# Stack transfers of the attention layers: destination partitions i, i+6, .., i+42 instead of 8i to 8i+7

## The edit

Transfer i of the six pairs (i from 0 to 5) writes its 8 rows to partitions i, i+6, .., i+42 instead of 8i to 8i+7, in q_stack and k_stack alike. Over the six pairs the same 48 partitions are filled. Their order within the contraction differs, and is the same in both stacks. Count, size, source, issue order, semaphores and readers of the transfers are as before.

```diff
@@ -933,8 +933,8 @@
                             if i == 4:
                                 sp.wait_ge(lo_ready, after(s, 2, 2))
-                            sp.dma_start(q_stack[8 * i:8 * i + 8, b, :, :], part[:, c, 0, :]).then_inc(stack_in[b], 16)
-                            sp.dma_start(k_stack[8 * i:8 * i + 8, b, :, :], part[:, d, 1, :]).then_inc(stack_in[b], 16)
+                            sp.dma_start(q_stack[i:i + 43:6, b, :, :], part[:, c, 0, :]).then_inc(stack_in[b], 16)
+                            sp.dma_start(k_stack[i:i + 43:6, b, :, :], part[:, d, 1, :]).then_inc(stack_in[b], 16)
```

## The computation

```python
q = proj(query, Wq, bq); k = proj(key, Wk, bk); v = proj(value, Wv, bv)   # (8, 16, 256, 8)
q = q * cos + _rotate_half(q) * sin
k = k * cos + _rotate_half(k) * sin
scores = jnp.einsum('bhqd,bhkd->bhqk', q, k) / math.sqrt(DK)
scores = jnp.where(mask, scores, jnp.float32(-1000000000.0))
p = jax.nn.softmax(scores, axis=-1)
x = jnp.einsum('bhqk,bhkd->bhqd', p, v)
return x.transpose(0, 2, 1, 3).reshape(b, s, d) @ Wo.T + bo
```

## Baseline

| what | before |
| --- | --- |
| time, median of 3 executions | 1888.33 us (1884.43 to 1894.84) |
| span of the profiled execution | 1887.1 us |
| TensorE busy (matmul) | 1463.2 us, 78% of the span |
| VectorE, ScalarE, GpSimd busy | 812.4, 682.4, 367.2 us |
| stack transfers | 288 of 64 KB: 96 + 96 in the cross layers, 48 + 48 in self |
| first fortieth of the span (loads from HBM) | DMA engines busy 0.4, 121 GB/s |
| TensorE idle before a first max matmul, released by a stack transfer | 22.3 us in 2 waits (cross0), 12.0 in 2 (self), 23.5 in 2 (cross1) |
| TensorE idle before a first exp matmul, released by peak_rows, cross1 | 43.8 us in 8 waits |
| the same, cross0 | in the rows below |

### Profiler output for the unedited kernel

One profiled execution on the slowest core, in us unless ns is written; L12 is line 12 of the kernel. 1 busy time (PEld: TensorE's weight loads), 2 busy tenths in 40 slices (PEclk: granted clock), 3 DMA queues, 4 the chain that ended last, 5 costly groups with the idle time before them and its releaser, 6 DMA issues. The chain is left out here.

```text
span 1887.1 us, 27059 instructions
## 1 busy us (share of the span) xinstructions
PE 1463.2 (78%) x9209; PEld 833.0 (44%) x9209; DVE 812.4 (43%) x2075; ACT 682.4 (36%) x1468; POOL 367.2 (19%) x451
## 2 busy tenths in 40 slices
PE   2699999638788747999757999999996367777465
PEld 1376776414344425666523334333332244454233
DVE  7476765324335256666522122222221243433565
ACT  1266666213333346777511221222212122323121
POOL 0477787111101032111210000000000110100100
PEclk9799999768989978999955566676667577877687
DMA  4200000031321130000012220222200223221000
GB/s 121 19 2 0 0 0 2 23 34 18 30 23 20 16 89 1 1 0 1 0 20 20 21 21 11 21 20 21 22 4 6 39 25 29 27 25 18 1 1 22
DMA packets 81036, 36.44 MB, mean 19 GB/s; under 512 B 30217, under 2 KB 77888, under 8 KB 80832
## 3 DMA queue, kind: packets, MB, share of 16 engines
q1 hardware_dynamic: 80144, 35.06, 14.9%
q10 hardware_dynamic: 816, 0.39, 0.2%
HBM read 12.83 MB, written 1.05 MB: 7 GB/s over the span
## 5 line engine op out<-in xcount | busy, mean ns | idle before, releaser
L1034 ACT ACTIVATE cross_probs<-cross_scores_exp 128x1024 f32<-128x1024 f32 (+1 forms) x128 | 117.3, 918 | 287.3 <-PE cross_scores_exp L1231 148.3
L1094 DVE TENSOR_REDUCE cross_peak<-cross_scores_max 128x2 f32<-128x512 f32 (+1 forms) x224 | 146.0, 685 | 142.9 <-PE cross_scores_max L1198 141.3
L1094 DVE TENSOR_REDUCE self_peak<-self_scores_max 128x2 f32<-128x512 f32 x128 | 88.5, 691 | 234.7 <-PE self_scores_max L1198 234.7
L1198 PE MATMUL self_scores_max<-k_stack,q_stack 96*128 96x256 bf16 x256 | 142.0, 644 | 0.0
L1220 PE MATMUL self_scores_exp<-q_stack,k_stack 128*128 128x256 bf16 x256 | 140.6, 639 | 0.0
L1034 ACT ACTIVATE self_probs<-self_scores_exp 128x1024 f32<-128x1024 f32 x64 | 65.6, 1025 | 199.3 <-PE self_scores_exp L1220 199.3
L1584 DVE TENSOR_TENSOR moe_h_low<-moe_h,moe_h_high 128x512 fp32r<-128x512 f32 x128 | 88.1, 689 | 75.7 <-ACT moe_h_high L1572 75.2
L516 POOL TENSOR_TENSOR seg_swapped<-seg_swapped,table 128x256 f32<-128x256 f32 x128 | 100.0, 781 | 66.5 <-DVE seg_swapped L622 66.5
L564 ACT ACTIVATE seg_probs<-seg_scores,seg_neg_peak 128x80 f32<-128x80 f32 x256 | 80.5, 327 | 81.5 <-DVE seg_neg_peak L625 81.5
L968 POOL TENSOR_TENSOR cross_full<-cross_term 128x256 f32<-128x256 f32 x32 | 23.2, 725 | 397.5 <-DVE cross_term L1089 397.5
L1569 ACT ACTIVATE moe_h<-moe_h,b 128x512 f32<-128x512 f32 x128 | 84.7, 662 | 38.2 <-PE moe_h L1616 33.1
(11 more groups left out here) (379 smaller groups left out, 3068.1 us busy)
## 6 DMA issues: line engine op xcount, KB each, us to landing
q_stack<-cross_part SPq DMA_DIRECT2D x96, 64.0 KB
k_stack<-cross_part SPq DMA_DIRECT2D x96, 64.0 KB
moe_raw<-in_L_ffn_W SPq DMA_DIRECT2D x16, 256.0 KB, 3.1
q_stack<-self_part SPq DMA_DIRECT2D x48, 64.0 KB
k_stack<-self_part SPq DMA_DIRECT2D x48, 64.0 KB
self_yT<-self_oT SPq DMA_DIRECT2D x128, 8.0 KB
seg_w_qkv<-in_L_attn_W_qkv SPq DMA_DIRECT2D x1, 1536.0 KB
self_v_flat<-self_vT SPq DMA_DIRECT2D x8, 128.0 KB
```

Of the source, the lines that this page charges most:

```text
L1034: act.activation(probs[:, n % RING, 0:cols], p2[n % 2][:, 0:cols], ACT.Exp, scale=score_scale).then_inc(exp_done, 1)
L1094: dve.reduce_max(peak[:, b, qh, h:h + nh], p1[n % 2][:].rearrange("p (h k) -> p h k", h=nh), AX.X)\
L1198: ins = mm(heads[:, i, k0:k0 + wide], lhs, heads_of(k_stack, b, h0 + i, k0, wide)[0:96], start=False, stop=(i == nh - 1 and k0 + wide == k ...
```

## Timing with the edit

Run time went down by 5.9%.

The changed kernel took 1777.24 us (median; 1769.95 to 1780.28) against 1888.56 us for the kernel before in the same measurement: a ratio of 0.9409, 95% interval 0.9384 to 0.9433, so 111 us less. Span of the profiled execution: 1775.8 us. The instructions of every engine are the same, in the same order.

A forecast was written before the change was run, and what follows sets the result against it. The prediction took TensorE to be bound, where the change acts, by DMAs it waits for. Savings of 15 + 5 + 8 (first fills), 42 (peak_rows waits) and 6 (clock) made 76 us, giving 1812 us, range 1772 to 1878.

The forecast's parts named there:

- The bottleneck: Stack transfers: writes crowd into few SBUF places at 50 to 58 GB/s; spread rows reach the issue limit, 7.4 us for twelve.
- First fills: Waits before first max matmuls: 7.5 us less per cross layer, 15 together, plus 5 in self and 8 in second batches.
- The small maximum-row transfer: TensorE's waits for peak_rows in the cross layers: some 3 us less in 14 of 16, 42 us.
- The clock: TensorE's clock, at half speed in a peak_rows wait: gives back perhaps 6 us more.
- The other side: Stack transfers: engines' handling of 512-byte pieces is the limit; with transfers 10% longer, 1898 us; chance of slower 0.06.
- Its second form: Stack transfers: scattered rows are handled more slowly; same 10% longer transfers, 1898 us, and same 0.06 chance of slower.

## Afterwards

### Why the prediction was right on the direction and short on the size

**Main cause.** Before each batch of an attention layer, twelve DMA copies of 64 KB bring the parts of q and k into two tensors, the stacks, from which TensorE computes the scores. Onto eight neighbouring partitions each, these copies ran at 49 GB/s; spread over every sixth partition they run at 98 GB/s, the rate at which they are issued. A batch's stacks are complete about 10 us after the first issue instead of 19 (376.70 to 395.61 us before, 377.82 to 387.54 us after). With that, both waits that hang on these copies shrink together: TensorE's wait for the small maximum-row transfer from 88.0 to 34.3 us, and its wait for the stacks from 57.8 to 26.4 us. That is 85 of the 111 us; most of the rest goes with TensorE's higher granted clock after the shorter waits. With the rows on every second partition the kernel took 1780.71 us, nearly the same, so it is the gap between rows that counts, not the factor six.

**The bottleneck.** The prediction read the low DMA rate at these copies as writes that crowd into few places, and expected it to rise to the issue's rate. The rise came as forecast. The reading of it was too simple. The Trainium skill, "SBUF — State Buffer", section "Door 1: The DMA port swizzle", puts four neighbouring partitions on one write port, about 27 GB/s. Two such ports lie near the 49 GB/s of eight neighbours, but taken for one copy at a time the figure does not match this case: with each copy split into two of four neighbouring partitions the rate was 55 to 58 GB/s, with the DMA engines 0.27 to 0.29 busy, and the first two copies of a batch onto eight neighbours each moved 64 KB in 0.6 to 0.7 us, with a peak of 179 GB/s. The measurement decides, and the port count alone doesn't give the rate. What the runs show in its place: eight neighbours are fast in the first two copies, and fall to 30 to 60 GB/s once a backlog has built up, with copies issued at 100 GB/s one behind the other. Another order of the same copies, without two in a row onto the same partitions, gave 62 GB/s and 30 us. Why the rest of the loss needs rows without a gap between them stays open, and so does whether the split copies were spared by having fewer rows or by being issued at 55 GB/s.

**First fills, forecast 28 us** (15 for the first batches of the cross layers, 5 for self, 8 for the second batches). Measured: 31.4 us less idle time before the first max matmuls of all three layers (57.8 to 26.4), in parts 15.8, 9.4 and 6.2 us. This step was right.

**The small maximum-row transfer, forecast 42 us** (3 us less in each of 14 waits). Measured: 53.7 us, about 3.8 us in each. The mechanism was right: with the copies held back until it had landed, the wait was 1.3 us.

**The clock, forecast 6 us.** This term was mis-sized most. In the two cross layers 102 us went (324.1 + 301.7 to 269.3 + 254.6 us), of which the waits for DMAs are 75.7 us; some 26 us are left. In a steady round of the first cross layer the granted clock was 0.92 before (half speed for some 4 us after the wait of 6.5 us) and is 1.00 after, where the wait is 1.9 us. How much faster the matmuls got can't be read off the changed kernel's trace, in which 52 records are missing. In the kernel with every second partition, where none is, TensorE's busy time in these layers was 17.6 us below that of the kernel before, its waits for these DMAs 77.3 us, and the layers 95.1 us shorter. So the clock was worth about 18 us there, three times the forecast, and nothing is left over.

**The step that was missing.** The prediction added up waits as if each were worth its own length. They are not: two waits ended almost together on the same slow copies. Each of three runs shortened the one and exposed the other. Holding the copies back cut the first wait to 1.3 us, made the second 12.3 us, and the kernel took 2011.27 us (one run) against 1886.69. Copies in twice as many pieces, each on spread partitions, cut the first to 1.4 us, made the second 4.8 us, and took 1892.89 us. Extra matmuls in the wait kept the clock at full speed and took 1889.06 us against 1886.87. Only copies that are themselves done sooner paid, as they shorten both. The prediction did not ask for this. That its sum came out on the right side is in so far luck: this change happens to shorten both waits, and had it only sped up the small transfer, the same sum would have been wrong.

**The other side** named by the prediction was that each engine's handling of 512-byte pieces sets the rate. It does not: the same pieces occupied an engine for 95 ns before and 31 ns after. Its second form, that scattered rows are handled more slowly, is ruled out by the same numbers.

### What to carry to other kernels

When DMAs between SBUF tensors write few partitions and follow each other closely, compare the DMA engines' busy share with the bytes per second: here a share of 0.60 at 49 GB/s meant that packets waited, and a gap of one partition between the rows (if the reader can take any order, as a contraction can) may double the rate. Before counting a wait as a gain, look for the next instruction that hangs on the same cause and how soon after it falls due: here two waits, whose ends lay 6 us apart (452.65 and 458.56 us in the run with extra matmuls), had to go together. Don't slow the issue to ease the crowding, as splitting did here: it freed the queue and lost the time again in issuing.

### What the runs showed of the hardware that was not expected

- Four neighbouring partitions per transfer took 55 to 58 GB/s at an issue rate of the same size, while eight neighbouring ones, issued at 100 GB/s, took only 49 GB/s: more work was offered, and less got through.
- In the steady rounds of the first cross layer TensorE waited 5.4 to 6.9 us for a 24 KB transfer on another engine's queue beside the copies onto eight neighbours, 1.3 to 1.4 us without any copies, and 1.4 to 1.8 us beside spread ones at 55 GB/s. So it was not the presence of copies but their crowding that held it up.
- A wait of TensorE of 1.9 us left the granted clock at 1.00 throughout a round. Waits of 6.5 us brought it to 0.5, and it was still 0.52 over the 4 us after them.
